# The first attention also computes the scores of each pair of blocks once

### Which function is being tuned?

```python
def _gat_layer(h, adj, W, b):
    att = h @ h.T / sqrt(128)
    A = softmax(where(adj > 0, att, -9e15), axis=1)
    A = A * 0.5; A = A.at[d, d].add(0.5)          # d = arange(n)
    mask = d < sum(adj[:, 0] != 0)                # these rows keep themselves
    A = where(mask[:, None], 0.0, A); A[d, d] = where(mask, 1.0, A[d, d])
    return relu(A @ (h @ W.T + b))

h = relu(layernorm(x))
x = x + gat_layer(gat_layer(h, adj, W0, b0), adj, W1, b1)
h = relu(layernorm(x))
a_hat = adj + eye(n)
dinv = sum(a_hat, axis=1) ** -0.5
x = x + ((a_hat * dinv[:, None] * dinv[None, :]) @ h) @ W.T + b
```

### What does the change do?

The first attention walks `SEQ` too: 72 units, of which 56 make a transposed second product. The adjacency comes in an order of pairs: for each unit right of the diagonal block, also a piece of 256 rows x 512 columns (`cols`) of the mirrored block, beside the pieces of rows. A fixed table (`casts_at`) says how many pieces ScalarE casts after each unit. `adjT` is laid out in halves of 256 rows. The partial sums of the first attention lie in parts of `adjT` that have not been loaded (`spare`), and move to the feature array (`rest_of`) before their place is loaded. Each exponential is single-buffered in place 0 of `prob` and its masked form in place 1. The results of the first attention are written straight into `high` and `low` (the rows of a finished block are read no more), so the DRAM store and reload are gone, and so is the ScalarE copy of the accumulator. The diff, cut to its core:

```diff
+        adj_pairs = adj.rearrange("(m p a) j -> m p a j", p=P, a=2)
...
-        adjT, adjT_at, _ = place("adjT", [P, NB, UNITS, BW], U16)
+        adjT, adjT_at, _ = place("adjT", [P, NB, 2, UNITS, BW // 2], U16)
...
+        spare = [place(f"spare{r}", [P, 2, NB, 2, P], F32, offset=adjT_at + r * blk)[0] for r in range(NB)]
...
+        LOADS, NEEDS = [], []
+        for b, u in SEQ:
+            if u % 4 == 0 or u == 2 * b or (b, u) == (0, 2):
+                wide = 2 if u % 4 == 0 and (b, u) != (0, 0) else 1
+                LOADS += [("rows", b, tt, u // 2, wide) for tt in range(RT)]
+            NEEDS.append(len(LOADS))
+            if u >= 2 * b + 2:
+                LOADS.append(("cols", b, u, b, 2))
+        BEGIN = 2 * RT
+        assert all(kind == "rows" and b == 0 and wide == 1 for kind, b, _, _, wide in LOADS[:BEGIN])
+        STEP_LOADS = [min(k for k, load in enumerate(LOADS) if load[1] == b) for b in range(NB)]
+
+
+        REST_AT = {(1, 4): 1, (2, 4): 2, (2, 5): 3, (3, 4): 4, (4, 4): 5, (5, 4): 6}
+
+        def unit_at(b, v):
+            return SEQ.index((b, 2 * b + v))
+
+        HELD = [(STEP_LOADS[2], unit_at(0, UNITS - 1)), (STEP_LOADS[5], unit_at(4, 0)), (STEP_LOADS[7], unit_at(6, 0))]
+        HELD += [(k, unit_at(*[bv for bv, r in REST_AT.items() if r == (b if kind == "rows" else 6)][0]))
+                 for k, (kind, b, at, c, wide) in enumerate(LOADS)
+                 if (kind == "rows" and 0 < b < NB - 2 and c + wide == NB) or (kind, b) == ("cols", 6)]
+
+        def may_cast(k, g):
+
+            return all(kk + NATS > k or at + 2 <= g for kk, at in HELD)
+
+        PACE, LEAD = 2.95, 10.0
+        casts_at, spent, k = [], 0.0, 0
+        for g, (b, u) in enumerate(SEQ):
+            while k < len(LOADS) and may_cast(k, g) and (k < NEEDS[g] + (g in PAIR) or PACE * sum(load[4] / 2 for load in LOADS[:k + 1]) <= spent + LEAD):
+                k += 1
+            assert k >= NEEDS[g] + (g in PAIR)
+            casts_at.append(k)
+            spent += (5.85 if g in PAIR else 3.2) + (0.9 if b == 0 else 0.0)
+        casts_at[0] = RT
+        casts_at.append(len(LOADS))
...
+                kind, b, at, c, wide = LOADS[k]
+                if k >= BEGIN:
+                    sp.wait_ge(cast_done, k - CHUNKS + (k >= BEGIN + CHUNKS))
+                done = first_loaded[k] if k < BEGIN else chunk_loaded[(k - BEGIN) % CHUNKS]
+                if kind == "rows":
+                    t = RT * b + at
+                    sp.dma_start(chunk_of(k), adj_rows[t // 2, t % 2, :, c * BW:(c + wide) * BW]).then_inc(done, 16)
+                else:
+                    sp.dma_start(chunk_of(k).rearrange("p (a j) -> p a j", a=2),
+                                 adj_pairs[at, :, :, c * BW:(c + 1) * BW]).then_inc(done, 16)
+
+            def place_free(k):
...
+                if kind == "rows" and 0 < b < NB - 2 and c + wide == NB:
+                    sp.wait_ge(rest_ready, b)
+                if k == STEP_LOADS[5]:
+                    sp.wait_ge(turned_used[0], 2 * PAIRS_BEFORE[4])
+                if (kind, b) == ("cols", 6):
+                    sp.wait_ge(rest_ready, 6)
+                if k == STEP_LOADS[7]:
+                    sp.wait_ge(part_kept[0], PAIRS_BEFORE[6])
...
-            def store_h1(b):
-                cols = slice(b * BW, (b + 1) * BW)
-                sp.wait_ge(h1_high, b + 1)
-                sp.dma_start(hiT_dram[:, cols], highT[:, :].bitcast(F32)).then_inc(h1_stored, 16)
-                sp.wait_ge(h1_low, b + 1)
-                sp.dma_start(loT_dram[:, cols], lowT[:, :].bitcast(F32)).then_inc(h1_stored, 16)
+                place_free(k)
+                done = first_landed[k] if k < BEGIN else landed[k % NATS]
+                if kind == "rows":
+                    to = adjT[:, b, at // 2, 2 * c:2 * (c + wide), at % 2 * P:(at % 2 + 1) * P]
+                else:
+                    to = adjT[:, at // 2, at % 2, 2 * c:2 * c + 2, :].rearrange("p n (a r) -> p (n a) r", a=2)
+                sp.dma_start_transpose(to, nat_of(k).bitcast(U16)).then_inc(done, 16)
...
+                if kind == "rows":
+                    t, = load_tiles(k)
+                    nc.scalar.activation(nat_of(k), chunk_of(k), ACT.Copy, accum_out=deg_part[:, t, c:c + 1]).then_inc(cast_done, 1)
+                else:
+                    to = nat_of(k).rearrange("p (n a j) -> p a n j", n=2, a=2)
+                    rows = chunk_of(k).rearrange("p (a n j) -> p a n j", n=2, a=2)
+                    for a, t in enumerate(load_tiles(k)):
+                        last = nc.scalar.activation(to[:, a, :, :], rows[:, a, :, :], ACT.Copy, accum_out=deg_part[:, t, c:c + 1])
+                    last.then_inc(cast_done, 1)
...
+            def exp_of(L, g):
+                wait(act, prob_ready[L], g)
+                if g - 1 in PAIR:
+                    act.wait_ge(exp_turned[L], 2 * PAIR[g - 1] + 2)
+                nc.scalar.activation(expo, pS[:, g % 2, :, :], ACT.Exp, scale=SCALE).then_inc(exp_ready[L], 1)
+
+            def first():
+                for g, (b, u) in enumerate(SEQ):
+                    act.wait_ge(scores_ready[0], g + 1)
+                    exp_of(0, g)
+                    if b == 0 and u % 2 == 0 and u // 2 + 1 < GROUPS:
+                        high_of_x(u // 2 + 1)
+                    if 0 < b < NB - 1 and u - 2 * b == 3:
+                        high_of_h1(b - 1)
+                    for k in range(casts_at[g], casts_at[g + 1]):
+                        cast_adj(k)
+                high_of_h1(NB - 2)
...
+            def keep_first_part(g):
+
+                b, u = SEQ[g]
+                p, r, s = PAIR[g], u // 2, u % 2
+                dve.wait_ge(turned_used[0], 2 * p + 2)
+                late = rest_of(r)[:, 2 * s:2 * s + 2, :]
+                part, sums = spare_part(r, s), part_sums[:, r - 1, 2 * s:2 * s + 2]
+                if b == 0:
+                    nc.vector.tensor_copy(part, got_part()[:, :, 0:E])
+                    nc.vector.tensor_copy(sums, got_part()[:, :, E]).then_inc(part_kept[0], 1)
+                elif r == NB - 1 and b == NB - 2:
+                    nc.vector.tensor_tensor(late, got_part(), late, ALU.add).then_inc(part_kept[0], 1)
+                else:
+                    moves = r == NB - 1 and b == NB - 3
+                    nc.vector.tensor_tensor(late[:, :, 0:E] if moves else part, got_part()[:, :, 0:E], part, ALU.add)
+                    nc.vector.tensor_tensor(late[:, :, E] if moves else sums, got_part()[:, :, E], sums, ALU.add)\
+                        .then_inc(part_kept[0], 1)
+
+            def make_rest(r):
+
+                dve.wait_ge(tiny_ready[0], 1)
+                dve.wait_ge(part_kept[0], PARTS[r])
+                if r == NB - 1:
+                    nc.vector.tensor_tensor(rest_of(r), rest_of(r),
+                                            tiny_row[:, :].rearrange("p (a d) -> p a d", a=1).broadcast_to([P, RT, W]),
+                                            ALU.add).then_inc(rest_ready, 1)
...
+            def mask(L, g):
+                b, u = SEQ[g]
+                dve.wait_ge(exp_ready[L], g + 1)
+                wait(dve, prob_used[L], g)
+                nc.vector.tensor_tensor(halves(weights), halves(expo), adj_unit(b, u), ALU.mult).then_inc(prob_ready[L], 1)
+
+            def mask_turned(L, g, k):
 
                 b, u = SEQ[g]
                 n = 2 * PAIR[g] + k
-                dve.wait_ge(exp_turned, n + 1)
-                wait(dve, turned_used, n - 1)
-                rows = slice(u % 2 * 2 * P, (u % 2 + 1) * 2 * P)
-                nc.vector.tensor_tensor(turned_prob[:, k, :, :], pTurn[:, :].rearrange("p (c j) -> p c j", c=2),
-                                        adj_unit(u // 2, 2 * b + k)[:, :, rows], ALU.mult).then_inc(turned_ready, 1)
+                dve.wait_ge(exp_turned[L], n + 1)
+                wait(dve, turned_used[L], n - 1)
+                nc.vector.tensor_tensor(turned(L, b, k), pTurn[:, :].rearrange("p (c j) -> p c j", c=2),
+                                        adj_unit(u // 2, 2 * b + k)[:, :, u % 2, :], ALU.mult).then_inc(turned_ready[L], 1)
+
+            def first():
+                for g, (b, u) in enumerate(SEQ):
+                    v = u - 2 * b
+                    for k in range(NEEDS[g - 1] + (g - 1 in PAIR) if g > 0 else 0, NEEDS[g]):
+                        has_landed(dve, k)
+                    mask(0, g)
+                    if b > 0 and v == 0:
+                        dve.wait_ge(prob_used[0], ROW_END[b - 1])
+                        first_post(b - 1, "A")
+                    if g - 1 in PAIR:
+                        keep_first_part(g - 1)
+                    if g in PAIR:
+                        has_landed(dve, NEEDS[g])
+                        mask_turned(0, g, 0)
+                    if b == 0:
+                        prepare_at(u)
+                    if b > 0:
+                        first_post(b - 1, first_post_at(b - 1, v).replace("A", ""))
```

(99 more changed lines are left out.)

451 lines of the change are left out of this document (201 added, 250 removed).

### What did one profiled run look like?

How to read it: one execution, slowest core, us unless ns; L and a number is a source line. 1 busy time by engine, 2 the same in 40 slices (tenths; PEclk the granted TensorE clock), 3 DMA queues, 4 the chain that set the end, 5 groups by cost and what they waited for, 6 DMA issues and landing times.

```text
span 975.5 us, 16200 instructions
## 1 busy us (share of the span) xinstructions
PE 954.6 (98%) x6598; PEld 871.1 (89%) x6598; DVE 541.2 (55%) x975; ACT 446.1 (46%) x649; POOL 68.2 (7%) x63
## 2 busy tenths in 40 slices
PE   6899999999999999999999999999999999899998
PEld 5899999999999999998999999999999999788886
DVE  4655444453535354535555665566666677855443
ACT  4655666666666666642111221211212122586664
POOL 2761000000000000002300000000000000000000
PEclk9999999999999999999999999999999999999999
DMA  9987898888888989861000000000000000301000
GB/s 209 260 163 186 198 230 214 212 218 230 200 233 211 218 210 228 205 186 51 2 1 4 11 12 1 12 12 1 11 12 11 12 23 23 99 32 33 12 22 24
DMA packets 105742, 103.22 MB, mean 106 GB/s; under 512 B 73152, under 2 KB 84160, under 8 KB 105664
## 3 DMA queue, kind: packets, MB, share of 16 engines
q1 hardware_dynamic: 105152, 101.94, 41.8%
q10 hardware_dynamic: 432, 0.20, 0.1%
q0 software_dynamic: 80, 0.02, 0.1%
HBM read 77.48 MB, written 7.86 MB: 87 GB/s over the span
## 4 chain that ended last, share of the span: by engine, by line
PE 94%; DVE 2%; DMA 1%; ACT 1%; issue 1%; SPq 0%; POOL 0%; DVEq 0%; ACTq 0%
PE pAcc L1191 36%; PE pMisc L1259 10%; PE pS L1109 9%; PE pS L1107 9%; PE pS L1108 9%; PE pS L1283 6%; PE pS L1284 6%; PE pTurn L1246 5%; DMA adjT<-nat 1%; PE pMisc L1268 1%; DMA chunk<-in_adj_dram 1%; DVE prob L980 1%; PE pMisc L1109 0%; PE pMisc L1108 0%; PE pMisc L1107 0%
## 5 line engine op out<-in xcount | busy, mean ns | idle before, releaser
L1191 PEld LDWEIGHTS pAcc<-feat,prob 128*128 128x128 f32 x3200 | 383.3, 192 | 18.5 <-DVE prob L980 5.0
L1191 PE MATMUL pAcc<-feat,prob 128*128 128x129 f32 x3200 | 394.0, 276 | 4.0 <-DVE prob L956 2.6
L956 DVE TENSOR_TENSOR prob<-prob,adjT 128x1024 f32<-128x1024 f32 x128 | 157.7, 1232 | 198.3 <-ACT prob L591 198.3
L613 ACT ACTIVATE prob<-pS 128x1024 f32<-128x1024 f32 x72 | 73.8, 1025 | 309.2 <-PE pTurn L1246 273.2
L591 ACT ACTIVATE prob<-pS 128x1024 f32<-128x1024 f32 x128 | 130.9, 1023 | 130.8 <-PE pS L1109 130.8
L1107 PE MATMUL pS<-high 128*128 128x512 f32 x400 | 175.4, 438 | 1.6 <-DVE low L693 1.6
L1109 PE MATMUL pS<-high,low 128*128 128x512 f32 x400 | 159.1, 398 | 0.0
L1108 PE MATMUL pS<-low,high 128*128 128x512 f32 x400 | 157.1, 393 | 0.0
L543 ACT ACTIVATE nat<-chunk 128x1024 uint8<-128x1024 f32 x124 | 130.3, 1051 | 9.8 <-DMA adjT<-nat 9.4
L1259 PE MATMUL pMisc<-feat,turned_prob 128*128 128x129 f32 x896 | 118.4, 275 | 0.0
L1259 PEld LDWEIGHTS pMisc<-feat,turned_prob 128*128 128x128 f32 x896 | 113.1, 191 | 4.8 <-DVE tiny_row L755 0.2
(11 more groups left out here) (128 smaller groups left out, 543.8 us busy)
## 6 DMA issues: line engine op xcount, KB each, us to landing
chunk<-in_adj_dram SPq DMA_DIRECT2D x124, 512.0 KB, 4.5
x_in<-in_x_dram SPq DMA_DIRECT2D x8, 256.0 KB, 6.0
x_block<-in_x_dram SPq DMA_DIRECT2D x8, 256.0 KB, 2.8
x_scratch<-mixed SPq DMA_DIRECT2D x8, 256.0 KB, 2.2
x<-x_scratch SPq DMA_DIRECT2D x8, 256.0 KB, 5.4
adjT<-nat SPq DMA_TRANSPOSE x124, 3.4
hiT_scratch<-highT SPq DMA_DIRECT2D x7, 256.0 KB, 4.9
loT_scratch<-lowT SPq DMA_DIRECT2D x7, 256.0 KB, 4.7
```

What stands on the lines that cost most here:

```text
L956: nc.vector.tensor_tensor(pr, pr, adj_unit(b, u), ALU.mult).then_inc(prob_ready[L], 1)
L1191: mm = nc.tensor.matmul(pAcc[:, t // 2, (t % 2) * W:(t % 2 + 1) * W], prob[:, buf, h, t * P:(t + 1) * P], feat[:, 2 * u + h, :], start=(fi ...
```

### How fast was the old version?

| | |
|---|---|
| time, median of 3 (lowest to highest) | 980.63 us (978.76 to 981.12) |
| span of the profiled execution | 975.5 us |
| its mean granted TensorE clock | 0.997 |
| TensorE matmul busy | 954.6 us (98%) |
| VectorE busy | 541.2 us (55%) |
| ScalarE busy | 446.1 us (46%) |
| last `mix` of the first attention begins / first transposes of the second | 444.7 us / 467.9 us |
| mean busy share of the DMA engines, 75 to 405 us | 0.83 to 0.90 |

### What was predicted before the run?

The prediction took TensorE to bound the first attention: 980.6 us before, less 29 gained on TensorE, plus 13 of waits, made 965. It put the likeliest case at 964 us, range 950 to 977.

### Faster or slower?

Change in run time: +2.6%.

The changed kernel took 1003.34 us (1000.84 to 1006.36, 4 executions) against 980.30 us of the kernel before on the same chip: 2.6% slower, ratio 1.0258 with a 95% interval of 1.0238 to 1.0277. The forecast was 964 us, in 950 to 977.

A forecast was written before the change was run, and what follows sets the result against it.

The forecast's parts named there:

- 13 us of waits: First attention: 4 us for the start, 4 us for late pieces, 5 us for VectorE's sum of the parts before `mix`.
- The gain: TensorE, first attention: 56 full units removed (178 us), a transposed product added to 56 others (149 us), 29 us to be had.
- The pace can be held: Adjacency stream, first attention: one piece per 2.92 us against 3.18, next to no slack; 4 us for start, 4 for late pieces.
- ScalarE has room: ScalarE in a paired unit: two casts of 1.05 us and one exponential fit in 5.84 us; no cost.
- VectorE's part: VectorE's sum of the parts stands before TensorE's `mix`: some 0.1 us in each of 56 units, 5 us more.
- The shared bank in the first row: Shared PSUM banks in the first attention's first row may cost TensorE 1 or 2 us, offset by dropped copies and reload.
- The handover: End of first attention: dropped copies and reload give back about the shared banks' 1 or 2 us; nothing in the sum.
- The way to the slower side: Adjacency loads: 512-column pieces in shorter runs slow the stream to 3.3 us a piece, about 985 us; slower: 0.08.

### Why was the prediction wrong?

The forecast was 964 us: 29 us gained on TensorE less 13 us of waits. Measured were 1003.3 us. The gain was there; the waits were 53 us.

**Main cause.** The first attention was timed as if TensorE's own work set it. Since the change, three other chains reach it: the adjacency stream (each piece is read, cast to bytes by ScalarE and transposed by a DMA) by way of ScalarE, VectorE's sum of the parts, and the shared PSUM bank in the first row. The stream is the largest: a third byte buffer between cast and transpose gave 7.3 us, and leaving the reads out on top of that another 12.5, about 20 us where the forecast had 8. The sum of the parts cost 9.9 us where it had 5, the order of the first row 5.2 and the passage between the attentions 8, where it had nothing in the sum. TensorE, full from 75 to 405 us before, was idle for 23.7 of the 420 us from 20 to 440, against 2.6 before; its busy time shows only part of the waits.

**The gain: right.** The claim was that a unit with a turned product takes 5.84 us and a plain one 3.18, that 56 of each leave 29 us, and that the second attention stays as it is. Undisturbed units took 5.83 us once the wait for the part was gone; with that wait gone, three byte buffers, a better order and no reads of the adjacency, TensorE was busy 54.9 of 55 us in the second row and the kernel took 962.8 us against 977.9 of the kernel before. What is missing from the 29 us lies in places told below: 8 us left in the first attention and 8 between the attentions and in the row behind.

**"The pace can be held": the step that failed.** The claim was that the stream holds one piece per 2.92 us, at a price of 4 us for the start and 4 for late pieces. The pace itself was read rightly: 2.8 us a piece from the casts at the start, and 2.81 measured over 75 pieces when the kernel before was made to ask for them as fast as they came. What failed was the price of the missing slack, about 20 us instead of 8. A stream with 4% to spare is late again and again, and ScalarE takes a cast and an exponential in one fixed order, so that a late piece stops the exponential of a unit that doesn't need it. ScalarE waited 103 us in its casts, against 9 before. Leaving the reads out, with every cast and transpose kept, took 13.7 us off the changed kernel, and 12.5 off the kernel that already had the third buffer, no wait for the part and a better order in the first row. What cures part of it: a third byte buffer, 7.3 us; issuing the next read ahead of the transpose, 5.2 us. The sentence "ScalarE has room" was right in busy time and beside the point: what matters is what stands in front of the exponential.

**VectorE's part: right cause, a quarter of the size per unit.** The forecast put 0.1 us on each unit in which TensorE waits before its main product (`mix`) until VectorE has added up the last part. It was 0.38 to 0.41: VectorE needs 0.42 us for the products and 0.15 us more for the sums of the weights, which now lie apart, and TensorE has only its 0.6 us of transposes in which to hide that and the hand-overs. The wait stood before the main product, where the second attention doesn't have it. Without it the kernel was 9.9 us faster, where the forecast had 5 us in the sum.

**The shared bank in the first row: too small.** The forecast was 1 or 2 us. The first row took 128.0 us where its parts make 106.8. Making the second half of the turned product before the scores, so that the part is kept meanwhile, took 6.2 us off the row and 5.2 off the kernel; most of the rest of the 21 us went with the third buffer (5.9 us) and the reads (4.3), down to 3.4. Some of it is TensorE's clock: at a mean of 0.94 from 75 to 130 us against 1.00 before, some 3 us of those 55 are lost, an estimate from these rows.

**The handover: taken as even, cost 8 us.** The forecast set the shared bank's delay against what the dropped copies would give back. Instead the finish of the last but one block fell into the handover, 17.1 us against 13.2 from the last exponential of the first attention to the first of the second. TensorE was then idle for 2.5 of 5 us, and its granted clock stood at 0.50, that is 1.2 GHz, for 10 us; the next row took 97.6 us instead of 93.3. Finishing that block earlier on VectorE and putting off feature work that nobody waits for shortened the handover to 14.2 us. The clock still fell in every profiled execution, so that its 4 us are read from the rows and no edit took them back; one execution of a later kernel, with both of these edits, whose mean granted clock was 1.000, took 969.4 us where the median was 974.2.

**The way to the slower side: named, but for the wrong reason.** The forecast's 985 us rested on short reads at 3.3 us a piece, a figure that no row gives. With the 56 mirrored pieces read in runs of 4 KB instead of 2 KB the kernel took 999.7 us, 1.6 us less beside its own kernel before, and the waits didn't fall. The runs weren't the cause.

What stays open: rows 2 to 8 keep 4.7 us over their parts with no reads at all, mostly in the fourth unit of a row (6.9 to 7.3 us), where the finished block is turned in the shared bank; that was seen and not taken apart. Nor was the DMA queue's own waiting for VectorE in the changed kernel, 12.4 us in three places, until the partial sums were out of the place that a piece goes to; with no reads it waited 16 us in the same places, beside those 4.7 us.

With the waits mended and the whole change kept, the kernel took 968.98 us, 1.1% less than the kernel before. The gain on TensorE was what the forecast said; the waits left 9.8 us of it in the best of these kernels.

### What carries over to other kernels?

When work is taken off the full engine, ask for each instruction it waits for what else stands in the same in-order queue ahead of it: a copy that waits for a buffer there is as good as on the critical path, whatever the busy share. A stream that must run at 96% of its ceiling isn't free; price it by a run with the reads left out. And a wait copied into a new place of the loop (here before the main product instead of before the turned one) is to be compared with the time that is left to hide it, not with the length of what it waits for.

### What did the runs show of the hardware?

TensorE's granted clock at the handover of the changed kernel, by stretches of 4 us (length, TensorE busy, granted clock, DMA share, GB/s):

```profile
468.00:472.00 4.00, 1.88 (x16) 1.00 0.00 0
472.00:476.00 4.00, 3.02 (x17) 0.58 0.00 0
476.00:480.00 4.00, 4.00 (x20) 0.50 0.03 6
480.00:484.00 4.00, 4.00 (x22) 0.64 0.00 0
```

TensorE was busy 1.88 of 4 us, and the clock fell from 1.00 to 0.50 behind that, while it was busy again. In the kernel before, the same passage had gaps of up to 1.1 us and the clock stayed at 1.00:

```profile
448.00:452.00 4.00, 2.90 (x22) 1.00 0.01 4
456.00:460.00 4.00, 3.32 (x30) 1.00 0.01 2
```

The Trainium skill, "TensorE: Matmul & The Clock Gate", section Part 1: The HAM clock gate, knows two states, 1.2 GHz when the engine has been idle and 2.4 GHz when busy; by that rule 0.50 is the lower one, and the trace agrees. A small pause here is paid twice: once as the pause, and once as about 10 us at half the clock. The first row has the same in small: 0.83 in the mean from 110 to 130 us, with TensorE busy 16.4 of those 20 us, against 1.00 before.

The transposes of the same 128 x 1024 pieces landed after 2.4 us with no reads beside them and after 3.9 us with them, in the median: the reads slow the transposes. Whether the transposes slow the reads no run shows.
